# Float16 halves of queries and keys, resident values and weights split once in an attention and mixture layer

### Which function is being tuned?

```python
def attn(x, Wq, Wk, Wv, Wo, bo):            # x (2, 1024, 128), W (128, 1024)
    q = (x @ Wq).reshape(b, s, 16, 64)      # k, v alike
    dot = jnp.einsum('bihd,bkhd->bhik', q, k)
    w = jax.nn.softmax(dot / jnp.sqrt(64.0), axis=-1)
    a = jnp.einsum('bhij,bjhd->bihd', w, v).reshape(b, s, 1024)
    return a @ Wo + bo
x = layernorm(x + attn(x, ...))
x = layernorm(x + mixture_of_experts(x, ...))   # not touched by the change
```

### What does the change do?

Queries and keys are scaled by a bound worked out from the largest absolute inputs and kept as float16 high and low parts; the exponential's scale undoes the scaling. The score and maxima matmuls read float16. The values of all 16 heads stay in SBUF and no longer go through DRAM. All of Wq and Wk is loaded once and split once, by ScalarE and VectorE, in space that the exponentials use later. The pairs run batch by batch. All 1024 columns of the low parts are subtracted on GpSimd. The pieces of queries and keys of the first pair wait for the bound, which needs the maxima of x and of all three weights. The first pair no longer projects a zero output of a pair before it.

```diff
-POOL_COLS = 896
+QK_TOP = 4096.0
+MAX_UNIT = 32768.0
...
-        wqk = sb("wqk", [P, 2, P], F32)
-        wqk_hi = sb("wqk_hi", [P, 2, P], F32R)
-        wqk_lo = sb("wqk_lo", [P, 2, P], F32R)
+        wqk_hi = sb("wqk_hi", [P, 2, H * HD], F32R)
+        wqk_lo = sb("wqk_lo", [P, 2, H * HD], F32R)
         xT_hi = sb("xT_hi", [P, T * P], F32R)
         xT_lo = sb("xT_lo", [P, T * P], F32R)
-        hi = sb("hi", [P, 2, S], F32R)
-        lo = sb("lo", [P, 2, S], F32R)
-
-        q_hh = sb("q_hh", [P, 2, 2, S], F32R)
-        q_lm = sb("q_lm", [P, 2, 2, S], F32R)
-        k_hl = sb("k_hl", [P, 2, 2, S], F32R)
-        k_h1 = sb("k_h1", [P, 2, 2, S], F32R)
-        vbuf = sb("vbuf", [P, 2, TB, 2, VW], F16)
+        hi = sb("hi", [P, 2, S], F16)
+        lo = sb("lo", [P, 2, S], F16)
+
+        q_hh = sb("q_hh", [P, 2, 2, S], F16)
+        q_lm = sb("q_lm", [P, 2, 2, S], F16)
+        k_hl = sb("k_hl", [P, 2, 2, S], F16)
+        k_h1 = sb("k_h1", [P, 2, 2, S], F16)
+        v = sb("v", [P, T, H, VW], F16)
         mx = sb("mx", [P, 2, TB], F32)
-        negm = sb("negm", [TB, 2, P], F32R)
+        negm = sb("negm", [TB, 2, P], F16)
...
+        wqk, wv = p32[:, 0:2, :], p32[:, 2, :]
...
-            def load_projection(pair_of_batch):
-                column = pair_of_batch * P
-                sp.dma_start(wqk[:, 0, :], io["Wq"][:, column:column + P]).then_inc(s_w, 16)
-                sp.dma_start(wqk[:, 1, :], io["Wk"][:, column:column + P]).then_inc(s_w, 16)
-
-            def load_values(row, par):
-                sp.dma_start(vbuf[:, par], io["v_dram"][row:row + 1, :, :, :].rearrange(
-                    "o p t (a c) -> p (o t) a c", a=2)).then_inc(s_v, 16)
...
-                    sp.dma_start(dst.bitcast(F32), src.bitcast(F32)).then_inc(s_head[a], 16)
-
-            load_projection(0)
+                    sp.dma_start(dst, src).then_inc(s_head[a], 16)
+
+            sp.dma_start(wqk[:, 0, :], io["Wq"]).then_inc(s_wq, 16)
             sp.dma_start(xT[:], io["xT"]).then_inc(s_xT, 16)
-            sp.dma_start(wv[:], io["Wv"]).then_inc(s_wv, 16)
+            sp.dma_start(wqk[:, 1, :], io["Wk"]).then_inc(s_wk, 16)
+            sp.dma_start(wv, io["Wv"]).then_inc(s_wv, 16)
...
+            for pp in range(PAIRS):
+                par = pp % 2
+                wo_row = pp % HALF * P
+                if pp:
+                    sp.wait_ge(s_misc, first_job(pp))
+                    sp.wait_ge(s_wo, 16 * pp)
+                sp.dma_start(mem["wo"][:, par, :], io["Wo"][wo_row:wo_row + P, :]).then_inc(s_wo, 16)
+                if pp + 2 < PAIRS:
+                    sp.wait_ge(s_used, first_job(pp) + 5)
+                    for a in range(2):
+                        sp.wait_ge(s_scores, PCH * pp + CH * (a + 1))
+                        sp.wait_ge(s_head[a], 96 * pp + 192)
+                        spread_head(par, a)
...
+            def project(pp, k, job):
+
+                batch, it = divmod(pp, HALF)
                 x = slice(batch * S + k % 2 * 512, batch * S + k % 2 * 512 + 512)
-                nc.tensor.matmul(bank, wqk[:, k // 2, :], xT[:, x], start=True, stop=True).then_inc(s_misc, 1)
-
-            def project(batch, k, job):
-
-                x = slice(batch * S + k % 2 * 512, batch * S + k % 2 * 512 + 512)
+                w = slice(it * P, (it + 1) * P)
                 pe.wait_ge(s_used, job)
-                nc.tensor.matmul(misc[:], wqk_hi[:, k // 2, :], xT_hi[:, x], start=True, stop=False)
-                nc.tensor.matmul(misc[:], wqk_hi[:, k // 2, :], xT_lo[:, x], start=False, stop=False)
-                nc.tensor.matmul(misc[:], wqk_lo[:, k // 2, :], xT_hi[:, x], start=False,
+                nc.tensor.matmul(misc[:], wqk_hi[:, k // 2, w], xT_hi[:, x], start=True, stop=False)
+                nc.tensor.matmul(misc[:], wqk_hi[:, k // 2, w], xT_lo[:, x], start=False, stop=False)
+                nc.tensor.matmul(misc[:], wqk_lo[:, k // 2, w], xT_hi[:, x], start=False,
                                  stop=True).then_inc(s_misc, 1)
...
-            def values(par, a, c, n, pair):
-
+            def values(pp, a, c, n):
+
+                batch, it = divmod(pp, HALF)
                 half, kk = divmod(c, CH // 2)
-                if a == 0 and c == 0:
-                    pe.wait_ge(s_v, 16 * pair + 16)
-                pe.wait_ge(s_subv, n + 1)
                 pe.wait_ge(s_subp, n + 1)
-                if kk == 0:
-                    pe.wait_ge(s_oevac, 4 * pair + 2 * a + half + 1)
+                if kk == 0 and n:
+                    pe.wait_ge(s_oevac, 4 * pp + 2 * a + half)
                 buf = c % 4
                 for kt in range(2):
-                    v = vbuf[:, par, 2 * kk + kt, a, :]
+                    vt = v[:, batch * TB + 2 * kk + kt, 2 * it + a, :]
...
-                buf = q = n if c is None else c
-                nc.scalar.activation(p32[:, q % 4, :], sps[:, buf % 2, :], ACT.Exp, bias=EXP_BIAS, scale=SCALE)
-                nc.scalar.activation(ph[:, q % 4, :], sps[:, buf % 2, :], ACT.Exp, bias=EXP_BIAS, scale=SCALE).then_inc(s_exp, 1)
+                nc.scalar.activation(p32[:, n % 4, :], sps[:, n % 2, :], ACT.Exp, bias=EXP_BIAS, scale=escale[:, 0:1])
+                nc.scalar.activation(ph[:, n % 4, :], sps[:, n % 2, :], ACT.Exp, bias=EXP_BIAS,
+                                     scale=escale[:, 0:1]).then_inc(s_exp, 1)
...
+                nc.scalar.activation(hi[:, k // 2, k % 2 * 512:(k % 2 + 1) * 512], src, ACT.Copy,
+                                     scale=scales[:, k // 2:k // 2 + 1]).then_inc(s_hi, 1)
...
-            def store_values(t):
-                act.wait_ge(s_vlo, 2 * t + 2)
-                b, i = divmod(t, TB)
-                dst = io["v_dram"][b * H // 2:(b + 1) * H // 2, :, i, :].rearrange("j p c -> p j c")
-                act.dma_start(dst, vt[:, t % V_BUFS].rearrange("p (j a) c -> p j (a c)", a=2))\
-                    .then_inc(s_vout[t % V_BUFS], 16)
-
...
+            act.wait_ge(s_wq, 16)
+            nc.scalar.copy(wqk_hi[:, 0, :], wqk[:, 0, :]).then_inc(s_whi, 1)
+            act.wait_ge(s_wk, 16)
+            nc.scalar.copy(wqk_hi[:, 1, :], wqk[:, 1, :]).then_inc(s_whi, 1)
+            act.wait_ge(s_bound, 4)
...
-            def low_parts(c, n):
+            def low_parts(n):
                 pool.wait_ge(s_exp, n + 1)
-                nc.gpsimd.tensor_tensor(pl[:, c % 4, 0:POOL_COLS], p32[:, c % 4, 0:POOL_COLS],
-                                        ph[:, c % 4, 0:POOL_COLS], ALU.subtract).then_inc(s_subp, 1)
+                nc.gpsimd.tensor_tensor(pl[:, n % 4, :], p32[:, n % 4, :], ph[:, n % 4, :],
+                                        ALU.subtract).then_inc(s_subp, 1)
...
-            def low_parts(c, n):
-                dve.wait_ge(s_exp, n + 1)
-                nc.vector.tensor_tensor(pl[:, c % 4, POOL_COLS:], p32[:, c % 4, POOL_COLS:],
-                                        ph[:, c % 4, POOL_COLS:], ALU.subtract).then_inc(s_subv, 1)
...
+                nc.vector.scalar_tensor_tensor(out=lo[:, k // 2, cols], in0=src, scalar=scales[:, k // 2:k // 2 + 1],
+                                               in1=hi[:, k // 2, cols], op0=ALU.mult,
+                                               op1=ALU.subtract).then_inc(s_used, 1)
...
+            for k, (loaded, part) in enumerate(((s_wq, wqk[:, 0, :]), (s_xT, xT[:]), (s_wk, wqk[:, 1, :]), (s_wv, wv))):
+                dve.wait_ge(loaded, 16)
+                nc.vector.tensor_reduce(tops[:, (1, 0, 2, 3)[k]:(1, 0, 2, 3)[k] + 1], part, AX.X, ALU.max,
+                                        apply_absolute_value=True).then_inc(s_top, 1)
+
+            dve.wait_ge(s_ones, 2)
+            dve.wait_ge(s_alltop, 1)
+            nc.vector.tensor_scalar(bound[:], alltops[:, 1:4], alltops[:, 0:1], None, ALU.mult).then_inc(s_bound, 1)
+            dve.wait_ge(s_bound, 1)
+            nc.vector.tensor_tensor(bound[:], bound[:], shares[:], ALU.mult).then_inc(s_bound, 1)
+            dve.wait_ge(s_bound, 2)
+            nc.vector.tensor_scalar(bound[:], bound[:], 1e-30, None, ALU.max).then_inc(s_bound, 1)
+            dve.wait_ge(s_bound, 3)
+            nc.vector.reciprocal(scales[:], bound[:]).then_inc(s_bound, 1)
...
+            nc.vector.scalar_tensor_tensor(out=escale[:], in0=bound[:, 0:1], scalar=SCALE, in1=bound[:, 1:2],
+                                           op0=ALU.mult, op1=ALU.mult)
+            nc.vector.tensor_copy(vinv[:], bound[:, 2:3]).then_inc(s_bound, 1)
```

More of the change, by code:

```diff
@@ L34, with jobs_of, has, first_job @@
 P1_TILE = 8
-V_BUFS = 4
 JOBS = {1: ("maxima", 1), 2: ("project", 0), 4: ("project", 1), 6: ("project", 2), 8: ("project", 3),
         10: ("maxima", 0), 11: ("turn", 0), 12: ("add", 0), 13: ("turn", 1), 14: ("add", 1)}
[L39 to L45, removed]
+def jobs_of(pp):
+    def has(kind, k):
+        if kind == "project":
+            return pp + 2 < PAIRS
+        if kind == "maxima":
+            return k == 1 or pp + 1 < PAIRS
+        return pp > 0
```

(196 more changed lines are left out.)

131 lines of the change are left out of this document (53 added, 78 removed).

### What does the profiler show before the change?

One profiled execution on the slowest core, in us unless ns is written; L12 is line 12 of the kernel. 1 busy time (PEld: TensorE's weight loads), 2 busy tenths in 40 slices (PEclk: granted clock), 3 DMA queues, 4 the chain that ended last, 5 costly groups with the idle time before them and its releaser, 6 DMA issues. The chain is left out here.

```text
span 970.6 us, 22204 instructions
## 1 busy us (share of the span) xinstructions
PE 813.6 (84%) x9046; PEld 650.0 (67%) x9046; DVE 750.9 (77%) x1137; ACT 638.4 (66%) x830; POOL 575.1 (59%) x353
## 2 busy tenths in 40 slices
PE   5779999999999999999999999999998100999700
PEld 2337878788888888878788888877776100889600
DVE  5676999899999999999999999998996810555322
ACT  4337887788878888888878878887796300444302
POOL 3306777677777777777777767777785175000074
PEclk9898999999999999999999999999998555999955
DMA  7993609554360724516163360724005011122112
GB/s 207 233 246 100 130 28 195 100 132 86 77 132 26 161 52 106 116 48 157 24 139 82 76 137 27 157 51 106 4 3 180 4 44 58 43 59 62 42 51 76
DMA packets 65682, 91.15 MB, mean 94 GB/s; under 512 B 7344, under 2 KB 48432, under 8 KB 65456
## 3 DMA queue, kind: packets, MB, share of 16 engines
q1 hardware_dynamic: 46384, 76.92, 34.0%
q10 hardware_dynamic: 17152, 8.59, 3.8%
q0 software_dynamic: 2048, 4.23, 1.4%
HBM read 22.47 MB, written 16.78 MB: 40 GB/s over the span
## 5 line engine op out<-in xcount | busy, mean ns | idle before, releaser
L467 POOL TENSOR_TENSOR pl<-p,ph 128x896 f16<-128x896 f32 x256 | 485.7, 1899 | 214.7 <-ACT ph L378 214.7
L507 DVE TENSOR_REDUCE mx<-mps 128x1 f32<-128x1024 f32 x256 | 311.7, 1218 | 52.4 <-PE mps L237 51.5
L377 ACT ACTIVATE p<-sps 128x1024 f32<-128x1024 f32 x256 | 263.9, 1031 | 121.8 <-PE sps L226 119.6
L378 ACT ACTIVATE ph<-sps 128x1024 f16<-128x1024 f32 x256 | 262.2, 1024 | 0.0
L511 DVE TENSOR_TENSOR pl<-p,ph 128x128 f16<-128x128 f32 x256 | 240.7, 943 | 2.1 <-ACT ph L378 2.1
L299 PEld LDWEIGHTS ops<-vbuf,ph 128*128 128x128 f16 x2048 | 187.2, 97 | 73.3 <-issue 59.1
L299 PE MATMUL ops<-vbuf,ph 128*128 128x65 f16 x2048 | 217.7, 194 | 2.0 <-DVE ao L549 2.0
L301 PE MATMUL ops<-vbuf,ph 128*128 128x64 f16 x2048 | 215.7, 195 | 0.0
L303 PE MATMUL ops<-vbuf,pl 128*128 128x65 f16 x2048 | 214.5, 192 | 0.0
L225 PE MATMUL sps<-q_hh,k_hl 128*128 128x512 f32 x512 | 205.7, 402 | 1.9 <-issue 1.4
L226 PE MATMUL sps<-q_lm,k_h 65*128 65x512 f32 x512 | 204.5, 399 | 0.0
(11 more groups left out here) (155 smaller groups left out, 942.4 us busy)
## 6 DMA issues: line engine op xcount, KB each, us to landing
q_hh<-hi SPq DMA_DIRECT2D x64, 256.0 KB, 4.8
v_dram<-vt ACTq DMA_DIRECT2D x16, 516.0 KB, 9.0
vbuf<-v_dram SPq DMA_DIRECT2D x16, 516.0 KB, 3.4
q_lm<-lo SPq DMA_DIRECT2D x32, 256.0 KB, 4.9
k_hl<-hi SPq DMA_DIRECT2D x32, 256.0 KB, 5.3
k_hl<-lo SPq DMA_DIRECT2D x32, 256.0 KB, 5.1
k_h<-hi SPq DMA_DIRECT2D x32, 256.0 KB, 5.4
w<-in_w1T SPq DMA_DIRECT2D x8, 352.0 KB, 4.2
```

The source lines that it names most:

```text
L377: nc.scalar.activation(p32[:, q % 4, :], sps[:, buf % 2, :], ACT.Exp, bias=EXP_BIAS, scale=SCALE)
L378: nc.scalar.activation(ph[:, q % 4, :], sps[:, buf % 2, :], ACT.Exp, bias=EXP_BIAS, scale=SCALE).then_inc(s_exp, 1)
L467: nc.gpsimd.tensor_tensor(pl[:, c % 4, 0:POOL_COLS], p32[:, c % 4, 0:POOL_COLS], ph[:, c % 4, 0:POOL_COLS], ALU.subtract).then_inc(s_subp, 1)
L507: nc.vector.tensor_reduce(mx[:, slot, qt:qt + 1], mps[:], AX.X, ALU.max).then_inc(s_mx, 1)
```

### How fast was the old version?

| what | us |
| --- | --- |
| median of 3 runs (973.78 to 977.1) | 976.85 |
| the profiled execution, its own time | 972.3 |
| its span in the profile | 970.6 |
| PE busy, share of the span | 813.6, 84% |
| PE weight loads busy | 650.0, 67% |
| VectorE busy | 750.9, 77% |
| ScalarE busy | 638.4, 66% |
| GpSimd busy | 575.1, 59% |

### What happened to the run time?

Faster: a run takes 4.6% less time than it did.

| | before | after |
| --- | --- | --- |
| median of 4 runs each on one chip, us | 975.32 | 929.45 |
| lowest to highest, us | 971.26 to 977.1 | 928.88 to 931.51 |
| profiled execution, its span, us | 970.6 | 928.2 |
| PE busy, us | 813.6 | 770.2 |
| PE weight loads busy, us | 650.0 | 527.0 |

The ratio of after to before over all these runs is 0.9539, with a 95% interval of 0.9502 to 0.9576; the medians lie 45.9 us apart.

A forecast was written before the change was run, and what follows sets the result against it. The prediction took TensorE's matmul stream to bound the 256 attention steps, 2.59 us each. From 976.85 us it took 38 for the loop and 8 for the start, giving 931 us; it predicted 930, range 905 to 955 us.

The forecast's parts named there:

- TensorE sets the loop, and float16 brings no half rate but only closer matmuls, 0.217 us each: Attention loop: six maxima and score matmuls take 1.30 us in place of 1.48, saving 0.15 to 0.2 us a step.
- VectorE's part, however large, buys nothing by itself: Attention loop: taking the low parts off VectorE saves no time by itself.
- GpSimd takes 2.17 us for 1024 columns and stays under TensorE: Attention loop: all low parts on GpSimd take about 2.25 us with its start, under TensorE's new mean of about 2.41.
- ScalarE stays below with 2.12 us a step: Attention loop: ScalarE, busy 82% of the loop or 2.12 us a step, does not become the limit.
- 2.44 us a step, 38 us for the loop: Attention loop: a step goes from 2.59 to 2.44 us, 0.15 us less over 256 steps, 38 us.
- The start gets 8 us shorter, 8.3 us from the stores that are gone and 3 from half-sized spreads, less 3 for the wait for the bound: Before the loop: ScalarE's 8.3 us store wait and 3 us of spreads go, waiting for input maxima costs 3: 8 us.
- weight reloads were off the path: Weight reloads, like the reload of values, were not on the path that sets the time; no saving counted.
- The mixture stays: Behind attention: the mixture, about 225 us, keeps its length.

The follow-up runs named there:

- a kernel with the change's start and an equally long loop: The changed kernel with the exponentials' scale as a constant in the instruction instead of read from SBUF: 927.79 us against 971.73.

### Why was the prediction right, and which of its steps were not?

The prediction was 930 us in a range of 905 to 955 us, and the measured median is 929.45 us. That the sum hit within 1 us is luck: the loop gave 44.8 us where 38 were counted, and the start gave nothing where 8 were counted. The mechanism of the loop was right in one half, and wrong on VectorE's share.

The main cause, as measured: the loop over the 256 steps is set by TensorE, and two parts of the change shorten it together. Float16 operands let the six matmuls of maxima and scores follow each other in 1.31 us instead of 1.48, and VectorE's share of the low parts, which would bind as soon as TensorE got quicker, went to GpSimd. Each compared with the unchanged kernel on the same chip: with float16 alone it took 942.39 us (29.3 less), with all low parts on GpSimd alone 966.36 us (5.4 less), with both 932.40 us (44.0 less), and with the whole change 929.45 us (45.9 less). The loop alone got shorter by 20.9, 6.0, 35.9 and 44.8 us. With VectorE's share put back into the changed kernel it took 964.34 us, which leaves 12 of the 46 us.

Step by step:

- "TensorE sets the loop, and float16 brings no half rate but only closer matmuls, 0.217 us each": right. The mean distances were 0.216 to 0.220 us where they had been 0.230 to 0.295 us, and the six together lost 0.17 us. At a granted clock of 1.00, the level of 2.4 GHz, 512 columns in 0.217 us are within 2% of one column a cycle. Whether the shorter weight load (98 ns, it was 189) or the narrower stream does it, no run here tells apart.
- "VectorE's part, however large, buys nothing by itself": nearly right in the kernel before, where dropping it alone gave 5.4 us, and wrong for the change. Next to float16 it decides. With float16 alone VectorE was 95% busy and the loop shrank by 20.9 us; with both by 35.9 us. The prediction compared VectorE with TensorE's old step, not with the new one: VectorE was busy for 93% of 2.59 us, which is 2.41 us a step, where the whole new step is 2.44 us.
- "GpSimd takes 2.17 us for 1024 columns and stays under TensorE": right, 2.13 us, 86% busy. It gave back little: TensorE waited 2.5 us in 300 for its low parts.
- "ScalarE stays below with 2.12 us a step": too low, and harmless. The exponentials went from 1026 to 1117 ns, because they now take their scale from SBUF, and ScalarE rose to 94%, 2.3 us a step. With the scale as a constant they took 1026 ns again, and the loop stayed at 609.5 us against 609.9. The Trainium skill, "ScalarE: Activation LUTs", section "What ACT_TABLE_LOAD costs", says that each pointer operand adds about 93 ns to such an instruction; the 91 ns of this trace agree.
- "2.44 us a step, 38 us for the loop": the step was right for the middle of the loop, 2.43 to 2.44 us in thirteen pairs, but the term was too small: 44.8 us. These thirteen pairs had taken 2.61 us a step in the mean and not 2.59, which makes 35.4 us where 31.2 had been counted. The first pair, which now has 24 matmuls less, went from 2.63 to 2.26 us a step, and the fifteenth, which projects nothing for a later pair, from 2.53 to 2.24: 10.5 us in 32 steps, where 0.15 us each had been counted, 4.8 us. The fifteenth shows how the two parts need each other: 2.46 us with float16 alone, 2.39 with the low parts alone, 2.24 with both. The last pair got slower, from 1.84 to 1.91 us (1.90 with the low parts alone).
- "The start gets 8 us shorter, 8.3 us from the stores that are gone and 3 from half-sized spreads, less 3 for the wait for the bound": failed. The value product began at 80.8 us, before at 80.6 us, and none of the three terms is borne out by the runs. The half-sized spreads were too small a term: float16 alone made the kernel 8.4 us shorter outside the loop (29.3 - 20.9), and float16 with all low parts on GpSimd 8.1 us (44.0 - 35.9); TensorE's wait for the first spread fell from 6.14 us to 0.89 and 0.81 us. In these two kernels the stores were still there, and ScalarE waited longer for them, 13.2 and 17.4 us; so its 8.3 us in the kernel before were not time that the start would give back one for one. What the stores alone were worth no run shows. The bound of all inputs was too small a term as well: the first half of queries was written at 17.76 us instead of 9.04, and TensorE's first maxima matmul began at 29.20 us, with float16 alone at 22.09. And one term is missing: VectorE's split of all weights, 2.45 and 4.21 us ahead of the first maximum, of which the prediction only said that weight reloads were off the path. With the split on GpSimd the kernel took 922.03 us, 5.8 us less than a kernel with the change's start and an equally long loop. So float16 won about 8 us outside the loop, and the bound and the split took them back, with whatever the missing stores gave.
- "The mixture stays": nearly. What follows the loop took 237.5 us, 2.2 us more, in one profile each.

VectorE's low part was long because of GpSimd. In the kernel before, 231 of the 256 subtractions on VectorE began while GpSimd's was running, and 230 of these ended 146 to 156 ns after GpSimd's had ended, however long that was (up to 1.98 us). The 25 that began with GpSimd idle took 270 to 293 ns. The two splits of the weights in the start of the changed kernel fit this: GpSimd's instructions ended at 28.71 and 34.15 us, VectorE's splits at 29.79 and 35.24 us, 1.1 us behind each. The Trainium skill, "SBUF — State Buffer", section "SBUF: two separate sides", says that a VectorE operation with two inputs in SBUF and a GpSimd operation that reads SBUF exclude each other for the whole instruction. The rows agree for VectorE, which waited, and in part for GpSimd: with float16 and all low parts on GpSimd, its subtraction that began at 380.67 us, 0.32 us before VectorE's split of weights ended, took 2.31 us and not 2.13, and so did five others like it.

### What carries over to other kernels?

When a change makes the limiting engine quicker, set every other engine's sum per step against the new step and not against the old one: VectorE's share was worth 6 us of the loop before the operands changed, 15 us beside float16 and 36 us in the whole change, and to try each part alone would have undervalued the pair. An engine's wait in the start is not what the start gives back: follow the wait of the engine that sets it. Work that is moved out of a loop into the start is not free there: look at what it stands in front of, and give it to an engine that is idle in that stretch. Where VectorE and GpSimd share an elementwise operation with two SBUF inputs, count VectorE's part by the time it takes beside GpSimd (0.94 us here in the mean), not by its columns (0.28 us).

### What did the runs show of the hardware?

- Float32r and float16 matmuls of 512 columns went at nearly the same rate, 0.233 and 0.217 us from start to start, while the weight load took 189 and 98 ns. What float32r cost beyond that was mostly at changes: 0.295 us between the two maxima matmuls.
- A scale from SBUF cost ScalarE 91 ns an instruction (1117 against 1026 ns, 1024 columns) and the subtraction of a piece on VectorE, which now multiplies by such a scale too, took 742 ns against 682 ns (512 columns); there the operation changed as well.
- VectorE's subtraction of 128 columns with both inputs in SBUF took 270 to 293 ns when it began with GpSimd idle, and up to 1.98 us when GpSimd was subtracting; it then ended 0.15 us after GpSimd. Its subtraction of 256 columns took 0.41 us with GpSimd idle and 2.10 us beside it, which held TensorE up for 0.76 us once in two pairs.
- TensorE's wait for the first spread of queries and keys was 6.14 us in float32r and 0.89 us in float16, half the bytes.
- ScalarE could be 94% busy without setting the pace.
